# Two transformer blocks on one core: where the routed experts' results are put together, and when the prefix counts are taken

**Profiler page.** One profiled execution on the slowest core, in us unless ns is written; L12 is line 12 of the kernel. 1 busy time (PEld: TensorE's weight loads), 2 busy tenths in 40 slices (PEclk: granted clock), 3 DMA queues, 4 the chain that ended last, 5 costly groups with the idle time before them and its releaser, 6 DMA issues.

```text
span 2662.1 us, 43422 instructions
## 1 busy us (share of the span) xinstructions
PE 2339.5 (88%) x14192; PEld 2044.0 (77%) x14192; DVE 1683.2 (63%) x3976; ACT 1225.6 (46%) x2326; POOL 445.7 (17%) x320
## 2 busy tenths in 40 slices
PE   5999969889999999999999999999999497787875
PEld 4899948677877787787877787787778386787875
DVE  5433367767767777677677677678677744545443
ACT  4111133355555555465555455455555324545543
POOL 3000022210010000000000000100000326555553
PEclk7667779989999999999999999999999798888888
DMA  6000000000000000000000000000000014454544
GB/s 196 1 0 0 0 14 18 21 17 1 1 18 1 14 5 1 18 1 1 18 1 1 18 1 1 18 1 1 2 1 1 33 63 162 142 155 130 160 140 107
DMA packets 70725, 98.86 MB, mean 37 GB/s; under 512 B 6160, under 2 KB 62224, under 8 KB 70480
## 3 DMA queue, kind: packets, MB, share of 16 engines
q1 hardware_dynamic: 62224, 85.86, 10.0%
q0 software_dynamic: 8288, 10.39, 2.2%
HBM read 77.67 MB, written 20.66 MB: 37 GB/s over the span
## 4 chain that ended last, share of the span: by engine, by line
issue 50%; PE 24%; DMA 10%; POOL 7%; DVE 5%; SPq 2%; ACT 1%; POOLq 0%; DVEq 0%; ACTq 0%
PE bank L1762 17%; DMA total<-ys,xg 9%; PE bank L1886 3%; POOL egu_lo L786 2%; POOL rows L770 1%; PE bank L1867 1%; PE bank L1893 1%; DMA wo<-in_w_o_dram 1%; POOL wkq_lo L832 1%; PE bank L2141 1%; SPq L599 1%; POOL wkq_hi L628 1%; DVE xrow L926 1%; DVE stats L887 1%; SPq L505 1%
## 5 line engine op out<-in xcount | busy, mean ns | idle before, releaser
L1710 ACT ACTIVATE pT_hi<-bank 128x512 fp32r<-128x512 f32 (+3 forms) x640 | 326.7, 533 | 386.0 <-PE bank L2141 384.9
L1354 DVE TENSOR_TENSOR pT_lo<-bank,pT_hi 128x512 fp32r<-128x512 f32 (+3 forms) x640 | 377.9, 607 | 129.4 <-ACT pT_hi L1710 118.7
L1682 ACT ACTIVATE prob<-prob,nmax 128x1024 f32<-128x1024 f32 (+7 forms) x384 | 343.0, 895 | 87.8 <-DVE nmax L1342 87.6
L1334 DVE TENSOR_SCALAR_CACHE_REDUCE prob<-bank 128x512 f32<-128x512 f32 (+2 forms) x576 | 321.8, 594 | 0.0
L2141 PE MATMUL bank<-ident,prob 128*128 128x128 f32 x2176 | 320.6, 272 | 0.0
L2141 PEld LDWEIGHTS bank<-ident,prob 128*128 128x128 f32 x2176 | 265.4, 140 | 56.3
L1762 PE MATMUL bank<-pT_hi,V_hi 128*128 128x512 f32 (+3 forms) x640 | 262.1, 410 | 29.8 <-DVE pT_lo L1354 29.5
L1762 PE MATMUL bank<-KT_hi,QT_hi 128*128 128x512 f32 (+3 forms) x640 | 258.3, 404 | 29.2 <-DVE prob L1334 23.8
L1762 PE MATMUL bank<-pT_hi,V_lo 128*128 128x512 f32 (+3 forms) x640 | 234.4, 366 | 0.0
L1762 PE MATMUL bank<-KT_hi,QT_lo 128*128 128x512 f32 (+3 forms) x640 | 233.8, 365 | 0.0
L1762 PE MATMUL bank<-KT_lo,QT_hi 128*128 128x512 f32 (+3 forms) x640 | 233.4, 365 | 0.0
(11 more groups left out here) (328 smaller groups left out, 5577.7 us busy)
## 6 DMA issues: line engine op xcount, KB each, us to landing
raw_gu<-in_gu_dram SPq DMA_DIRECT2D x48, 704.0 KB, 4.6
raw_dn<-in_down_dram SPq DMA_DIRECT2D x24, 640.0 KB, 4.9
rows<-blank SPq DMA_DIRECT2D x1, 5934.0 KB, 28.7
xg<-rows SPq DMA_DIRECT2D x23, 258.0 KB, 2.7
wmod<-in_wmod_dram SPq DMA_DIRECT2D x2, 1536.0 KB, 9.0
x<-in_x_dram SPq DMA_DIRECT2D x4, 512.0 KB, 9.2
wkq<-in_w_k_dram SPq DMA_DIRECT2D x16, 128.0 KB, 2.3
wkq<-in_w_q_dram SPq DMA_DIRECT2D x16, 128.0 KB, 2.4
```

The lines of the kernel that those rows point to most:

```text
L1334: ins = dve.tensor_scalar(p[:, at0 + c * CH:at0 + c * CH + n], b[:, 0:n], 1.0, LOWEST, ALU.mult, ALU.max, accum_out=p[:, at0 + width + c:a ...
L1354: dve.tensor_tensor(pT_lo[:, s, r0:CH], bank[S_RING + s][:, r0:CH], pT_hi[:, s, r0:CH].bitcast(F32), ALU.subtract).then_inc(s_plo, 1)
L1682: return act.activation(p, p, ACT.Exp, bias=nmax[:, q, r:r + 1], accum_out=rsum[:, half, q, r:r + 1])
L1710: act.activation(pT_hi[:, s, r0:CH], bank[S_RING + s][:, r0:CH], ACT.Copy).then_inc(s_phi, 1)
```

**Old kernel.**

- time, median of 3: 2652.76 us (2647.78 to 2667.68)
- the profiled execution: 2663.91 us
- its span: 2662.1 us
- TensorE busy (PE): 2339.5 us, 88%
- VectorE busy (DVE): 1683.2 us, 63%
- ScalarE busy (ACT): 1225.6 us, 46%
- GpSimd busy (POOL): 445.7 us, 17%
- `DMA total<-ys,xg` in the chain that ended last: 9% of the span

**Reference program.**

```python
base_y = _silu_mul_mlp(xt, base_gate_up, base_down)          # 256 -> 2 x 704 -> 256
rw = jax.nn.softmax(logits.astype(jnp.float32), axis=-1)
top_w, top_e = jax.lax.top_k(rw, TOP_K)                      # TOP_K = 2, 8 experts
top_w = top_w / top_w.sum(axis=-1, keepdims=True)
combine = (jax.nn.one_hot(top_e, E, dtype=x.dtype) * top_w[..., None]).sum(1)
gu = jnp.einsum('th,ehi->eti', xt, expert_gate_up)
g, u = jnp.split(gu, 2, axis=-1)
out = jnp.einsum('eti,eih->eth', _silu(g) * u, expert_down)
moe_y = jnp.einsum('eth,te->th', out, combine)
return (moe_y + base_y).reshape(B, S, Hd)                    # then x + gate * this
```

**Change tried.** Each slot's results are stored in the order of their places to a DRAM tensor `answers` by one ordinary DMA of SyncE. After the last slot GpSimd gathers them by token, 32 indirect loads of 128 rows (`part[0]`, `part[1]`), VectorE adds the two parts to `x` in SBUF quarter by quarter, and SyncE stores each quarter to the output. `total` and every DMA with addition are gone. The prefix counts (`counted`) run ahead of the base expert on TensorE, and the routing steps are spread from its first tile on, four a tile. The first routed expert's weights are rounded on ScalarE, no longer on GpSimd. The first four slots are written out (`HEAD`), the loop has four rounds of four, and three slots follow.

```diff
@@ buffers
-        total = nc.dram_tensor("total", (S + P, D), F32)
+        answers = nc.dram_tensor("answers", (TILES * TS, D), F32)
+        part = [sb(f"part{k}", [P, NT, D], where=late) for k in range(2)]
@@ SyncE
+                def store_answers(u, j, n):
+                    sp.wait_ge(e_y, n(2))
+                    sp.dma_start(answers[bass.ds(u * TS, TS), :].rearrange("(a p) d -> p a d", p=P), ys[j % 2][:, :, :]).then_inc(e_out[j % XG], 16)
-                for c in range(NC_):
-                    sp.wait_ge(x_done[3], 1 + (c + 1) * TC)
-                    sp.dma_start(total[c * CH:(c + 1) * CH, :].rearrange("(t p) d -> p t d", p=P),
-                                 x[:, c * TC:(c + 1) * TC, :]).then_inc(e_base, 16)
@@ SyncE, ahead(): order of the loads of a slot
                     sp.wait_ge(e_glo, n(2, 3))
                     load_gu(e, 0)
-                    if not isinstance(u, int) or u >= 1:
-                        sp.wait_ge(e_add, n(32, LANDED - 32))
-                    load_rows(u + 2, s)
+                    store_answers(u - 2, j - 2, n)
+                    load_rows(u + 2, (j + 2) % XG)
                     sp.wait_ge(e_glo, n(2, 4))
                     load_gu(e, 1)
                     sp.wait_ge(e_dlo, n(1, 1))
                     load_dn(e)
@@ SyncE, after the last slot
-                sp.wait_ge(e_add, LANDED + 32 * TILES)
-                sp.dma_start(out, total[0:S, :]).then_inc(stored, 16)
+                for c in range(NC_):
+                    sp.wait_ge(e_sum, 2 * c + 2)
+                    sp.dma_start(out[c * CH:(c + 1) * CH, :].rearrange("(t p) d -> p t d", p=P),
+                                 x[:, c * TC:(c + 1) * TC, :]).then_inc(stored, 16)
@@ GpSimd
-                for k in range(KB):
-                    pool.wait_ge(e_gu[k], 32)
-                    pool.tensor_copy(egu_hi[1][:, k, :], raw_gu[:, k, :]).then_inc(e_ghi0, 1)
-                def rows_ready(a, n):
-                    pool.wait_ge(e_y, n(2, a + 3))
-                    pool.wait_ge(e_add, n(32, LANDED + 16 * a))
-                def add_rows(u, a):
-                    pool.indirect_dma_start(total[:, :], bass.IndirectOffsetOnAxis(xg[u % XG][:, a, D + 1:ROW].bitcast(I32), 0),
-                                            ys[u % 2][:, a, :], None, compute_op=ALU.add).then_inc(e_add, 16)
                 with pool.Fori(0, ROUNDS) as i:
-                    for u in range(2, 2 + EVERY):
-                        for a in range(2):
-                            rows_ready(a, number(u - 2, i))
-                            next_lo(a, half_of(u + 1), number(u, i))
-                            add_rows(u - 2, a)
+                    for u in range(HEAD, HEAD + EVERY):
+                        for k in range(KB):
+                            next_lo(k, half_of(u + 1), number(u, i))
+                for u in range(TILES - XG, TILES):
+                    rows_out(pool, u)
+                pool.wait_ge(work_full, E_FRONTS + 2 * UNITS * TILES)
+                for c in range(NC_):
+                    for k in range(2):
+                        for t in range(c * TC, (c + 1) * TC):
+                            pool.indirect_dma_start(part[k][:, t, :], None, answers[:, :],
+                                                    bass.IndirectOffsetOnAxis(where_i[:, k, t:t + 1], 0)).then_inc(e_part[2 * c + k], 16)
@@ VectorE, base expert
+                at = work.next()
+                dve.wait_ge(work_full, at + 1)
+                dve.tensor_copy(place[:, :, :].rearrange("p t e -> p (t e)"), bank[at % WORK][:, 0:(NT + 1) * E]).then_inc(work_free, 1)
...
-                        if c:
-                            for _ in range(3):
-                                next(routed, None)
-                    base_lo(c * FT + FT - 1)
-                    if c == 0:
...
                         for _ in range(4):
                             next(routed, None)
@@ VectorE, end
+                for c in range(NC_):
+                    xc = x[:, c * TC:(c + 1) * TC, :]
+                    for k in range(2):
+                        dve.wait_ge(e_part[2 * c + k], 16 * TC)
+                        if k:
+                            dve.wait_ge(e_sum, 2 * c + 1)
+                        dve.tensor_tensor(xc, xc, part[k][:, c * TC:(c + 1) * TC, :], ALU.add).then_inc(e_sum, 1)
@@ VectorE, weighted(): what frees ys
-                wait(dve, e_add, n(32, LANDED - 3 * 32))
+                rows_out(dve, u - 2, i)
@@ ScalarE, base expert
-                    if c == 0:
-                        work.next()
+                    if c == NC_ - 2:
+                        for k in range(KB):
+                            act.wait_ge(e_gu[k], 32)
+                            act.activation(egu_hi[half_of(0)][:, k, :], raw_gu[:, k, :], ACT.Copy).then_inc(e_ghi, 1)
@@ TensorE, base expert
+                counted()
                 pe.wait_ge(m_raw[1], 2)
...
                     if c == 0:
-                        counted()
```

More of the change, by code:

```diff
@@ L199, in two_blocks @@
         rows = nc.dram_tensor("rows", (TILES * TS, ROW), F32)
-        total = nc.dram_tensor("total", (S + P, D), F32)
+        answers = nc.dram_tensor("answers", (TILES * TS, D), F32)
         raw_gu = sb("raw_gu", [P, KB, 2 * F1], where=st)
         raw_dn = sb("raw_dn", [P, FT, D], where=st)
+        late = ExitStack()
+        part = [sb(f"part{k}", [P, NT, D], where=late) for k in range(2)]
+        late.close()
         egu_hi = [sb(f"egu_hi{n}", [P, KB, 2 * F1], F32R, where=st) for n in range(2)]
@@ L346, in two_blocks @@
         e_xg = [sem(f"e_xg{n}") for n in range(XG)]
-        e_ghi0 = sem("e_ghi0")
         e_ghi = sem("e_ghi")
@@ L359, in two_blocks @@
         e_y = sem("e_y")
-        e_add = sem("e_add")
-        e_base = sem("e_base")
+        e_out = [sem(f"e_out{n}") for n in range(XG)]
+        e_part = [sem(f"e_part{n}") for n in range(2 * NC_)]
+        e_sum = sem("e_sum")
         s_w = sem("s_w")
@@ L456, in two_blocks @@
         BASE = gu1.shape[0] - 1
-        SPARE = P // 32
-        LANDED = 16 * SPARE
+        E_FRONTS = m_base + m_count[0] * sum(m_banks[0]) * NC_ + 2 * NC_ * KB + 1 + sum(m_banks[1]) * NC_
         UNITS = 3
         EVERY = 4
-        ROUNDS = (TILES - 3) // EVERY
-        assert TILES == 3 + ROUNDS * EVERY and FT == 2 * UNITS and 2 * FLAST <= P
+        HEAD = 4
+        ROUNDS = (TILES - HEAD) // EVERY
+        TAIL = HEAD + ROUNDS * EVERY
+        assert TAIL < TILES and FT == 2 * UNITS and 2 * FLAST <= P
         def units(experts, front, back):
@@ L475, in half_of, with rows_out @@
             return (u + 1) % 2
+        def rows_out(eng, u, i=None):
+            if u >= 0:
+                landed = 16 * (u // XG + 1)
+                eng.wait_ge(e_out[u % XG], landed if i is None else i * 16 + landed)
         def number(u, i=None):
@@ new lines, in ahead @@
+                def ahead(u, j, n, at2, at1, i=None, rows_too=True, dn_too=True):
+                    if rows_too:
+                        e = owner_of(at2)
+                        sp.wait_ge(e_glo, n(2, 3))
+                        load_gu(e, 0)
+                    if j >= 2:
+                        store_answers(u - 2, j - 2, n)
+                    if rows_too:
+                        load_rows(u + 2, (j + 2) % XG)
+                        sp.wait_ge(e_glo, n(2, 4))
+                        load_gu(e, 1)
+                    if dn_too:
+                        e = owner_of(at1)
+                        sp.wait_ge(e_dlo, n(1, 1))
+                        load_dn(e)
@@ new lines, in ahead_fixed @@
+                def ahead_fixed(u):
+                    ahead(u, u, number(u), slice(u + 2, u + 3), slice(u + 1, u + 2), None, u + 2 < TILES, u + 1 < TILES)
+                for u in range(HEAD):
+                    ahead_fixed(u)
+                with sp.Fori(0, ROUNDS) as i:
+                    for j in range(HEAD, HEAD + EVERY):
+                        u = i * EVERY + j
+                        ahead(u, j, number(j, i), bass.ds(u + 2, 1), bass.ds(u + 1, 1), i)
+                for u in range(TAIL, TILES):
+                    ahead_fixed(u)
@@ L592, in _ @@
+                for u in range(TILES - 2, TILES):
+                    store_answers(u, u, number(u + 2))
+                for c in range(NC_):
+                    sp.wait_ge(e_sum, 2 * c + 2)
+                    sp.dma_start(out[c * CH:(c + 1) * CH, :].rearrange("(t p) d -> p t d", p=P),
+                                 x[:, c * TC:(c + 1) * TC, :]).then_inc(stored, 16)
+                sp.wait_ge(stored, 16 * NC_)
             if stop >= 1:
@@ L610, in _ @@
                 experts()
-                sp.wait_ge(e_add, LANDED + 32 * TILES)
-                sp.dma_start(out, total[0:S, :]).then_inc(stored, 16)
-                sp.wait_ge(stored, 16)
             else:
@@ L636, in _ @@
             pool.memset(blank[:, 0:D + 1], 0.0).then_inc(e_blank, 1)
[L637 to L640, removed]
```

(100 more changed lines are left out.)

**Estimate beforehand.** The prediction took GpSimd's additions into `total` and the splits behind them to bound each 18.4 us slot, leaving TensorE's work plus 1.1 us of waits. 2653 - 99 - 16 + 33 = 2571 us, range 2545 to 2610.

**Effect.** The edit saved 3.4% of the run time.

| | before | after |
|---|---|---|
| time, median | 2660.22 us (2647.78 to 2669.1, 4 runs) | 2568.86 us (2562.34 to 2571.02, 4 runs) |
| span of the profiled execution | 2662.1 us | 2560.6 us |
| TensorE busy | 2339.5 us, 88% | 2289.3 us, 89% |
| GpSimd busy | 445.7 us, 17% | 415.7 us, 16% |

The ratio is 0.966, with a 95% interval of 0.9605 to 0.9706. To see where the time went, the span of one profiled execution of each kernel is cut at three marks that both have: the start of the rounding of the router's weights on VectorE (`rt_hi`), the first transposition of the first slot's rows, and the last `ys`.

What follows compares the result with a forecast made beforehand.

Steps and rivals of the forecast that it cites:

- three terms: Forecast changes to the 2653 us: 99 us less in the slots, 16 less before them, 33 more at the end.
- The slots: Second expert phase: without GpSimd's additions a slot falls from 18.4 to 13.7 us, saving 99 us over 21 slots.
- The rival: Second expert phase: raw weight buffer and its DMA queue keep the slot at 18.4 us, total 2670; no separate chance.
- The counts: Before the base expert: early prefix counts start the row scatter some 25 us sooner, hidden behind that expert, saving 16 us.
- The tail: After the last `ys`: store, 32 gathers, landing, sums and last store take 56 us, 33 more than before.
- The sum: Whole kernel: 2653 - 99 - 16 + 33 = 2571 us.

**Why the prediction was right.**

The forecast was 2571 us, and 2568.86 us were measured. The mechanism held, and each of the three terms came out within 8 us, though inside the largest one three pieces were off.

- **The slots.** I said that the additions into `total` set the slot's 18.4 us through GpSimd's order, that TensorE's work is 12.6 us, and that about 1.1 us of waits for loads and splits would remain: 13.7 us and 99 us less in all. That is the main cause, and it is shown: with the additions alone left out of the old kernel its slots took 312.0 us instead of 416.4, against 310.3 with the change. It was mostly the order: with the additions kept, and only the splits and one load of weights put ahead of the waits for them, the slots took 339.5 us. The mis-sized pieces are these. The 1.1 us of waits were 0: TensorE is busy in the loop without a pause. Its own work is 13.04 us and not 12.6, which was meant to hold all of it: 102 matmuls take 12.60 us and the four transpositions 0.44. And the gain of a slot, 5.4 us and not 4.7, came 19 times and not 21, since the old kernel's first three slots did not yet take 18.4 us: 102 us, with 4 more from the first slots and the last. In all 106.1 us were saved, not 99.
- **The rival.** I gave as the strongest way to the other side that the single buffer of raw weights and its queue set the 18.4 us. With that load put forward alone the old kernel took 1.0024 times its time (0.9994 to 1.0054): it fell. But it was the second limit in line. With the splits put forward alone the slots took 366.1 us, with that load forward as well 339.5.
- **The counts.** I said that with the prefix counts ahead of the base expert the scatter of the rows would begin some 25 us earlier and hide behind it, worth 16 us; measured were 24 us earlier and 13.6 us. TensorE had stood still for 17 us of the scatter's 45, not for all of it. It paid some of the 17 back, since it now waits 7.7 us for the router's choice, where it waited 4.6 us for VectorE before, and the counts take it 5.7 us, where they took 3.7. With the counts alone put back the stretch was 13.7 us longer.
- **The tail.** I forecast 33 us more for the store, the gathers and the sums behind the last slot; measured were 29.6: the 32 gathers took 40.9 us to issue (forecast 43), the last sum shows with 1.2 us (2) and from its end to the end of the span passed 3.6 us (6).
- **The sum.** The three terms came to -82 us and measured -90.1, while the median of the kernel before had moved up from 2652.76 to 2660.22 us with one more run. That the total was met within 2 us is luck, these two misses against each other; the sizes of the terms, within 7.1, 2.4 and 3.4 us, are what the forecast earned.

On one point a page of the Trainium skill explains why the addition sat in GpSimd's order at all. "DMA: Bandwidth & Descriptors", section "SWDGE vs HWDGE vs iDMA", has adding up during a DMA as possible only from GpSimd, while a plain transfer may be issued by SyncE. The traces agree as far as they go: the additions are GpSimd's (5.1 us to land in the loop, in the median, for half a slot's results), and the plain stores of the same bytes, a whole slot's at a time, went out on SyncE and took 4.9 us in the loop, with nobody waiting for them there.

**What to carry to other kernels.**

When an engine both issues DMAs and computes, look at what stands behind each wait for a landing in its order: two landings of 4 and 7 us, under which nothing of it ran, cost 5.4 us of each slot here, and a new order of the same work (with one tiny instruction added to carry the waits) gave about three quarters of that back without a new algorithm. Take the limits away in the order in which they bind, for the second one's remedy alone measured as nothing here (2667.24 us against 2659.64, within the noise). And price the end as well as the loop: work taken out from under the loop came back as 41 us of gathers in which TensorE is idle.

**What the runs showed of the hardware.**

VectorE and GpSimd lengthened each other's instructions. From the timelines of the kernel after, GpSimd's splits and then VectorE's instructions (start, length in us; `x2` are two instructions in one line):

```profile
2346.88 7.32 POOL L799 TENSOR_TENSOR egu_lo<-raw_gu,egu_hi 128x1408 fp32r<-128x1408 f32 x2 [5.74 <-ACT egu_hi L1593]
```

```profile
2342.99 0.69 DVE L1240 TENSOR_TENSOR eh_lo<-eh,eh_hi 128x512 fp32r<-128x512 f32 x1
...
2347.84 0.87 DVE L1300 SCALAR_TENSOR_TENSOR ys<-bank,xg,gates 128x256 f32<-128x256 f32 x2
2350.11 0.69 DVE L1255 TENSOR_TENSOR eh<-bank,sil 128x512 f32<-128x512 f32 x1 [1.39 <-PE bank L1780]
2351.50 3.25 DVE L1240 TENSOR_TENSOR eh_lo<-eh,eh_hi 128x512 fp32r<-128x512 f32 x1 [0.70 <-ACT eh_hi L1626]
```

`eh_lo` takes 0.69 us while GpSimd is idle and 3.25 us when it meets the split that ends at 2354.20; `eh` and `ys`, which read a PSUM bank, are not held up beside the same split. Over the whole kernel the splits' mean is 3671 ns, where it was 3226 before, and VectorE is busy 30 of 40 us in the loop, where it was 20. The Trainium skill, "SBUF — State Buffer", section "SBUF: two separate sides", states that a VectorE instruction with two SBUF inputs and a GpSimd instruction that reads SBUF exclude each other for their whole length. The trace agrees within 0.14 us: `eh_lo` ends at 2354.75, 0.55 us after the split, where it would end 0.69 us after it, had all of its work come behind the split. It cost nothing here, since TensorE never waited in the loop.

An indirect gather of 128 rows of 1 KB costs GpSimd 0.95 us and 0.30 us of gap, as the scatter does, so 32 of them take the 41 us of the tail, while the landings (2.7 to 3.8 us) hide behind one another. GpSimd's issuing, and not the transfer, sets the pace.
